# A gated recurrent block on one core: one scan for a pair's decays, tokens normalised sooner into three buffers, statistics joined on GpSimd, another order on TensorE around both norms of h

## The chip, the core and the metric

The kernel runs on one core of a Trainium2 chip, on its five engines: TensorE (PE, with its weight loads PEld), VectorE (DVE), ScalarE (ACT), GpSimd (POOL) and SyncE (SP, which here only issues DMAs). The metric is the device time of one execution in microseconds, as the median of several runs.

## The reference

The input x is (16, 512, 128): 16 sequences of 512 tokens. Cut to what matters:

```python
xn = layernorm(x)                                   # mean and variance of each token
def attn(x):                                        # x is xn here
    a = rmsnorm(x, norm1_w)
    z, xBC, dt_raw = split(a @ in_proj_w.T)         # 256, 288, 4
    xBC = silu(conv_b + causal_conv4(xBC, conv_w))
    u, B, C = split(xBC); B, C = B/|B|, C/|C|       # 256, 16, 16
    dt = softplus(dt_raw + dt_bias); A = exp(A_log)
    # per head and state, over the 512 steps of a sequence:
    #   S  = 1 / (1 + dt^2 A)
    #   w  = S * (w - dt*A*ys + dt*B*u);  ys = ys + dt*w;  o = ys . C
    out = (o + D*u) * silu(z)
    h = x + out @ out_proj_w.T
    hn = rmsnorm(h, norm2_w)
    return h + (silu(hn @ gate_w.T) * (hn @ up_w.T)) @ down_w.T
g = silu(int8_quantised_matmul(xn, weight_q, weight_scale) + bias)
result = x + attn(xn) * g
```

The step's 2x2 matrix has complex eigenvalues. The kernel therefore works with a running sum of ln(1 + dt^2 A) (the decays, summed anew in each chunk of 128 steps) and a running sum of angles, in turns, whose sines and cosines turn keys and queries; within a chunk the recurrence is then a masked product of scores, and between chunks a scan.

## The kernel before

**Tiling.** The sequences go in 8 pairs (PAIRS); a pair is T = 1024 tokens, NT = 8 tiles or chunks of P = 128, CB = 4 to a sequence. The 16 lanes of a head's state times 4 heads times 2 sequences fill the 128 partitions for all that is per step (dt, lg, sr, big, th, trig, kb, qm). The pairs run in a software pipeline, `stage(k, par)` for k = -1 to 7, each engine with its instructions in a fixed order written out by hand and semaphores between them. Stage k finishes pair k (scores, outputs, both norms of h, feed-forward, result), makes the scores' inputs of pair n = k + 1 (decays, angles, keys, queries, convolution of u), and normalises the tokens of pair k + 2; x of pair k + 3 is loaded (`load_x`) and its statistics taken. Stages 0 to 5 have all of this, stage 6 no pair to normalise, stage 7 only the end of the last pair.

**Steps that the change touches.** On VectorE: `token_stats` (L1026 bn_stats of eight tiles, L1031 eight bn_aggr), `shift_of_tokens` (L1045), `rms_normalise` (L1051, xr), `token_scales` (L1055 reduce, L1057 xscl of 8 elements, L1059), `quantise` (L1064), `sum_decays` (L1193, four scans, one a chunk), `angles` (L1207 turns the arctangents into turns, L1210 scans them), `add_mixer` (L1127, h into the buffer hx), `rms_normalise_h` (L1145), `keys` and `queries` (L1234, L1247), `convolve` (L1080, three taps to each half of u), `feed` (L1187). On ScalarE: `evacuate_quantised` (L874), `evacuate_keys` (L774), the exponentials of the decays (L802, L807), a table load and `half_angles` (L877, L879), `sines`, `chunk_decays` (L814), `squares` of h (L784), `last_tap` (L825), `normalise` (L896, xn from xa), `gate` (L970), `scale_quantised` (L796), `place_own_queries` (L820), `silu_u` (L901), `front_tokens` (L831), `evacuate_u` (L778), `front_tap` (L836), `silu_g` (L964). On GpSimd: `norm_factors` (L301 to L312), the differences of the decays (L334 to L345), `factors_of_h` (L319), the products for keys and queries (L359 to L372), scale and bias of g (L377, L379), and the result (L393, L395). On TensorE: `quantised_to_features` (L612), `outputs_from_state` (L509), `keys_to_tokens` (L454), `outputs_within` (L495), `output_projection` (L517), `project` (L405), `z_last` (L597), `normalised_to_features` (L547), `gate_up` (L532), `front_tokens` (L428), `u_to_tokens` (L449), `front_bc` and `front_dt` (L436, L442), `down` (L555).

**What sets the order.** An engine waits at an instruction until its semaphores are there, and everything behind it on that engine waits too. PSUM is five tiles, W0, W1, W2 (1024 columns), X and Y (512), so many waits are for a tile to be read. `sg` is one buffer: `gate(f)` waits for `feed(f - 1)`. The last lines of TensorE's stage are

```python
parts_in_place(n)            # waits for kc_in, qd_ready (place_own_queries), qc_ready
pe.wait_ge(uT_ready, 2 * n + 2)
pe.wait_ge(gsilu, 3 * k + 3)
down(k, 0)
scores(n, 0, 0)
down(k, 1)
```

and they stay as they are. SyncE's DMAs of a stage go in one queue, in the order xf, rt, kc, qf, xa, out; kc waits for `keys`, qf for `queries`.

## Time and profile before

| | |
|---|---|
| median of 3 runs | 464.62 us (462.94 to 464.74) |
| the profiled execution: its own time, its span | 462.95 us, 461.2 us |
| busy: PE, DVE, ACT, POOL | 404.0 (88%), 385.8 (84%), 324.4 (70%), 253.5 us (55%) |
| one stage in the middle | 51.3 us |

The span is the time between the first and the last instruction that the profile shows. A busy share is an average over stages with different limits; PE's includes time in which matmuls only overlap. Times in the rows are microseconds from the start of the span. The stage that the rows are taken from is that of k = 3, about 202.4 to 253.6 us; stages 1 to 5 repeat it within a few hundredths.

### The profile page before, as it was taken

To read this page: it belongs to the slowest core of one execution; us is meant where nothing else is said; L and a number is where in the kernel's file an instruction comes from. 1 tells how busy PE (TensorE), PEld (TensorE's weight loads), DVE (VectorE), ACT (ScalarE), POOL (GpSimd) and SP (SyncE) were. 2 spreads that over 40 slices of the span, in tenths; PEclk is the share of its full clock that TensorE was granted. 3 is DMA by queue.
4 is the path that set the end of the run, shared out by engine and by line. 5 is a ranking of instruction groups with operands and counts; after the bars stand their busy time and mean duration, and the time that the engine had idled before them with its cause. 6 is when DMAs were issued, how large, how long until landed. Compare 5 with 4: busy or idle time off the path is not lost.

```text
span 461.2 us, 12033 instructions
## 1 busy us (share of the span) xinstructions
PE 404.0 (88%) x4982; PEld 258.9 (56%) x4982; DVE 385.8 (84%) x604; ACT 324.4 (70%) x621; POOL 253.5 (55%) x221
## 2 busy tenths in 40 slices
PE   8724899989998989998999989998998998889876
PEld 3211475468644875467734874377644864377535
DVE  6888898899989998899979998899979898616433
ACT  2498887877689668877689668977689758620530
POOL 5152564756748484847739483848657523742260
PEclk9856899999999999999999999999999999989989
DMA  5104300502041031403041022303040123003001
GB/s 174 46 9 101 84 9 15 126 2 82 22 92 45 6 100 36 102 2 92 13 92 45 24 81 55 85 1 94 10 91 2 50 56 87 5 1 94 1 0 46
DMA packets 34118, 24.01 MB, mean 52 GB/s; under 512 B 4624, under 2 KB 29584, under 8 KB 34064
## 3 DMA queue, kind: packets, MB, share of 16 engines
q1 hardware_dynamic: 34064, 23.25, 19.2%
q8 instruction: 39, 0.64, 0.6%
q14 instruction: 15, 0.12, 0.1%
HBM read 9.87 MB, written 4.19 MB: 31 GB/s over the span
## 4 chain that ended last, share of the span: by engine, by line
DVE 45%; PE 19%; ACT 18%; issue 12%; POOL 3%; SPq 1%; DMA 1%; DVEq 0%; ACTq 0%; POOLq 0%
PE W L532 5%; PE W L555 4%; DVE gs L1091 4%; ACT xn L896 4%; DVE u L1109 3%; DVE u L1080 3%; DVE xscl L1057 3%; DVE xr L1051 3%; DVE bst L1026 2%; ACT hnx L784 2%; DVE th L1210 2%; DVE u L1119 2%; DVE bc L1169 2%; DVE big L1193 2%; DVE ff L1187 2%
## 5 line engine op out<-in xcount | busy, mean ns | idle before, releaser
L532 PE MATMUL W<-hnT,wgu 128*128 128x512 f32 (+1 forms) x192 | 90.9, 612 | 2.3 <-ACT hnT L788 1.4
L1080 DVE SCALAR_TENSOR_TENSOR u<-W,col,u 128x1018 f32<-128x1018 f32 (+2 forms) x48 | 61.3, 1276 | 5.0 <-ACT u L825 4.0
L532 PEld LDWEIGHTS W<-hnT,wgu 128*128 128x128 f32 (+1 forms) x192 | 32.9, 184 | 42.5 <-issue 33.3
L405 PE MATMUL W<-xrT,win 128*128 128x512 f32 x96 | 47.9, 624 | 4.2 <-DVE qm L1241 4.2
L555 PEld LDWEIGHTS W<-wd,ff 128*128 128x128 f32 (+1 forms) x384 | 44.0, 191 | 8.3 <-issue 6.6
L555 PE MATMUL W<-wd,ff 128*128 128x128 f32 (+1 forms) x384 | 46.8, 279 | 1.4 <-ACT uT L778 1.3
L319 POOL TENSOR_TENSOR hst<-hst,mhalf 128x4 f32<-128x4 f32 x16 | 17.6, 1098 | 54.6 <-ACT hnx L784 54.6
L393 POOL TENSOR_TENSOR g<-g,hx 128x512 f32<-128x512 f32 x14 | 16.6, 1183 | 46.7 <-DVE hx L1133 46.7
L1091 DVE TENSOR_TENSOR gs<-W,row 128x1024 f32<-128x1024 f32 x32 | 38.8, 1211 | 3.9 <-PE W L467 3.9
L495 PE MATMUL W<-gs,uT 128*64 128x128 f32 x512 | 35.3, 279 | 5.8 <-DVE u L1109 5.7
L970 ACT ACTIVATE sg<-W 128x1024 f32<-128x1024 f32 (+1 forms) x24 | 24.4, 1018 | 20.2 <-PE W L532 14.9
L359 POOL TENSOR_TENSOR ke<-kc,rt 128x1024 f32<-128x1024 f32 x8 | 15.8, 1970 | 37.6 <-issue 24.3
L467 PE MATMUL W<-qcb,kc 32*32 32x96 f32 (+3 forms) x2048 | 34.0, 235 | 0.0
L1187 DVE TENSOR_TENSOR ff<-sg,W 128x1024 f32<-128x1024 f32 (+1 forms) x23 | 27.8, 1209 | 6.5 <-PE W L532 6.5
L495 PEld LDWEIGHTS W<-gs,uT 128*64 128x64 f32 x512 | 27.4, 136 | 10.4 <-DVE u L1109 7.7
L467 PEld LDWEIGHTS W<-qcb,kc 32*32 32x32 f32 x2048 | 28.3, 104 | 6.2 <-issue 5.1
L405 PEld LDWEIGHTS W<-xrT,win 128*128 128x128 f32 x96 | 17.5, 197 | 25.2 <-issue 20.2
L369 POOL TENSOR_TENSOR qcb<-q,rt 128x768 f32<-128x768 f32 (+2 forms) x24 | 30.5, 1298 | 0.6
L1051 DVE TENSOR_TENSOR xr<-xn,st 128x1024 f32<-128x1024 f32 x8 | 16.0, 1996 | 11.2 <-ACT xn L896 10.7
L377 POOL TENSOR_TENSOR g<-g,row 128x1024 f32<-128x1024 f32 x8 | 18.9, 2362 | 9.9 <-ACT g L796 9.9
L784 ACT ACTIVATE hnx<-hx 128x129 f32<-128x129 f32 x64 | 19.0, 299 | 7.2 <-DVE hx L1127 7.2
L449 PE MATMUL W<-row,u 128*128 128x128 f32 x128 | 17.3, 294 | 6.4 <-ACT u L901 6.4
(165 smaller groups left out, 1001.3 us busy)
## 6 DMA issues: line engine op xcount, KB each, us to landing
xa<-in_x SPq DMA_DIRECT2D x8, 512.0 KB, 4.0
kc<-kk SPq DMA_DIRECT2D x32, 128.0 KB, 2.4
qf<-qq SPq DMA_DIRECT2D x32, 128.0 KB, 2.4
xf<-in_x SPq DMA_DIRECT2D x8, 512.0 KB, 5.4
out<-res SPq DMA_DIRECT2D x16, 256.0 KB, 2.9
rt<-rx SPq DMA_DIRECT2D x32, 24.0 KB, 1.8
row<-in_rows SPq DMA_DIRECT2D x1, 384.0 KB, 4.0
wgu<-in_w_gu SPq DMA_DIRECT2D x1, 352.0 KB, 3.5
```

Of the source, the lines that this page charges most:

```text
L369: TT(qc[:, :, i, SUB * (i + 1):].rearrange(blocks, t=SUB), q0b[:, :, i + 1:, :], later.unsqueeze(3).broadcast_to([P, NT, NSUB - 1 - i, SUB ...
L405: return mm(W[:, SEQ * b:SEQ * b + SEQ], w, xrT[:, par, b, TAPS - 1:], start=True, stop=True)
L467: last[e] = mm(W[s0:s0 + SUB, SEQ * e + P * j + s0:SEQ * e + P * j + P], kc[r, CB * b + j, s0:s0 + SUB], qc[r, CB * b + j, i, s0:], start= ...
L495: i_ = mm(W0[DH * e:DH * e + DH, SEQ * c_ + P * j:SEQ * c_ + P * j + P], uT[:, CB * b + j, DH * hh:DH * hh + DH], gs[:, hh, P * j:P * j + ...
L532: return mm(W[0:w, SEQ * b:SEQ * b + SEQ], wgu[:, which, P * f:P * f + w], hnT[:, SEQ * b:SEQ * b + SEQ], start=True, stop=True)
L555: i_ = mm(W0[:, P * j:P * j + P], ff[0:w, f, P * j:P * j + P], wd[0:w, f, :], start=(f == 0), stop=(f == 2))
L784: A(hnx[:, j, :], hx[:, j, :], ACT.Square, accum_out=hst[:, 0, j:j + 1]).then_inc(h_sq, 1)
L970: A(sg[0:w, :], (W0 if has_n or f == 0 else W2)[0:w, :], ACT.Silu).then_inc(gsilu, 1)
L1051: V.tensor_tensor(xr[:], xn[:, par], st[:, 4, :].unsqueeze(2).broadcast_to([P, NT, P]), ALU.mult).then_inc(xr_ready, 1)
L1080: V.scalar_tensor_tensor(uv, W[:].rearrange("p (b t) -> p b t", b=BP)[:, :, 0:SEQ - sh], c(C_CW + TAPS * c_ + i), uv, ALU.mult, ALU.add).t ...
L1091: V.tensor_tensor(gs[:, 2 * c_:2 * c_ + 2, :].rearrange("p e (c t) -> p (e c) t", t=P), chunks((W1, W2)[c_][:]), mask2, ALU.mult).then_inc ...
L1187: V.tensor_tensor(ff[0:w, f, :], sg[0:w, :], W[0:w, :], ALU.mult).then_inc(ff_ready, 1)
```

## The change

- **Decays.** `lg` becomes a view of `lgx` (128 x 4 x 129, a zero ahead of each chunk), and `sum_decays` becomes one scan over 516 elements with factors `resets` that are 0 at each chunk's start and 1 elsewhere, instead of four over 128.
- **Angles.** The factor that makes turns of arctangents moves from VectorE (L1207) to a Copy on ScalarE in `half_angles`.
- **Tokens.** xn has three buffers (`xnx`, one for each pair modulo 3), and h is added into the same buffer; hx is gone. ScalarE's `normalise(k + 2)` moves from behind `silu_z_last` to right behind `half_angles`. VectorE's `rms_normalise` moves from behind `feed(0)` to between the two halves of `rms_normalise_h`, with `keys` behind both; `token_scales` moves from behind `feed(2)` to behind `feed(0)`; `token_stats(k + 3)` stands right behind `feed(2)`.
- **Statistics.** From pair 1 on the eight bn_aggr and L1045 leave VectorE. GpSimd joins the halves of bn_stats (seven small operations), makes the factor and the shift in `norm_factors(k + 3)` behind the bias of g, and the factors of the rmsnorm in `rms_factors(k + 2)` where `norm_factors` stood.
- **TensorE.** `outputs_from_state(k, 0)` goes ahead of `quantised_to_features`; one half of the first projection of u goes behind `keys_to_tokens(k, 1)`; one `z_last` goes ahead of `output_projection(k, par, 1)`; the first `gate_up` is issued by halves; `front_tokens` goes ahead of `keys_to_tokens(n, 0)`.
- **ScalarE's order.** `last_tap(n, 0)` and the first copy of hnT go ahead of the table load; `chunk_decays` goes behind `silu_z_last`; `place_own_queries` goes from ahead of `silu_u(n, nxt, 1)` to behind `front_tap`.
- **SyncE.** `load_x(k + 3)` goes ahead of the DMAs of kc and qf.

```diff
+        xnx = sb("xnx", [P, 3, NT, P + 1])
+        lgx = sb("lgx", [P, CB, P + 1])
+        lg = lgx[:, :, 1:]
+        resets = sb("resets", [P, CB, P + 1])
...
                     lanes(rt, rx, lambda a, phase: a, rt_in)
+                    if has_load(k):
+                        load_x(k + 3)
...
+            def join_halves(m):
+                pool.wait_ge(stats, NT * (m + 1))
+                reused(pool, xn_ready, NT * m)
+                even, odd = bst[:, :, 0:3], bst[:, :, 3:6]
+                TT(mv[:, :, 0], even[:, :, 1], odd[:, :, 1], ALU.add).then_inc(halves, 1)
+                TT(mv[:, :, 1], even[:, :, 1], odd[:, :, 1], ALU.subtract).then_inc(halves, 1)
+                TT(mv[:, :, 2], even[:, :, 2], odd[:, :, 2], ALU.add).then_inc(halves, 1)
+                pool.wait_ge(halves, 3 * m)
+                TT(mv[:, :, 0:3:2], mv[:, :, 0:3:2], part[:, 0:2, :].rearrange("p i c -> p c i"), ALU.mult).then_inc(joined, 1)
+                TT(mv[:, :, 1], mv[:, :, 1], mv[:, :, 1], ALU.mult).then_inc(joined, 1)
+                pool.wait_ge(joined, 4 * m - 2)
+                TT(mv[:, :, 1], mv[:, :, 1], part[:, 2, :], ALU.mult).then_inc(joined, 1)
+                pool.wait_ge(joined, 4 * m - 1)
+                TT(mv[:, :, 1], mv[:, :, 1], mv[:, :, 2], ALU.add).then_inc(joined, 1)
+                pool.wait_ge(joined, 4 * m)
...
+                if m:
+                    TT(st[:, 6, :], mv[:, :, 0], st[:, 1, :], ALU.mult).then_inc(shift, 1)
+
+            def rms_factors(m):
+                reused(pool, xr_ready, m)
...
                     TT(g[:], g[:], row[:, R_BIAS, :].unsqueeze(1).broadcast_to([P, NT, P]), ALU.add).then_inc(g_bias, 1)
+                    if has_load(k):
+                        norm_factors(k + 3)
...
+                outputs_from_state(k, 0)
                 if has_n:
                     quantised_to_features(n)
-                outputs_from_state(k, 0)
-                if has_n:
                     pe.wait_ge(xqT_ready, n + 1)
...
                 keys_to_tokens(k, 1)
+                if has_n:
+                    pe.wait_ge(gs_ready, NH * (2 * k + 1) + 2)
+                    project_sequence(W1, win[:, DI:DI + P], nxt, 0)
...
-                project(W1, win[:, DI:DI + P], nxt, u_mm)
+                project_sequence(W1, win[:, DI:DI + P], nxt, 1).then_inc(u_mm, 1)
+                pe.wait_ge(state, 2 * k + 2)
+                z_last(n, nxt, 0, X[:])
...
+                pe.wait_ge(hnT_ready, 2 * k + 1)
+                gate_up_sequence(k, W0, 0, 0, 0)
                 normalised_to_features(k, W0[:, SEQ:T], 1)
-                gate_up(k, W0, 0, 0)
                 pe.wait_ge(sz_ready, 3 * n + 1)
-                gate_up(k, W2, 1, 0)
+                gate_up_sequence(k, W2, 1, 0, 0)
+                pe.wait_ge(hnT_ready, 2 * k + 2)
+                gate_up_sequence(k, W0, 0, 0, 1).then_inc(gu_mm, 1)
+                gate_up_sequence(k, W2, 1, 0, 1).then_inc(gu_mm, 1)
...
                 A(sr[:], sr[:], ACT.Arctan).then_inc(atan, 1)
+                act.wait_ge(atan, n + 1)
+                A(sr[:], sr[:], ACT.Copy, scale=2.0 / TWO_PI).then_inc(turns, 1)
...
-                place_own_queries(n)
-                evacuate_keys(n, 0)
                 silu_u(n, nxt, 1)
                 if has_norm(k):
                     front_tokens(k + 2, par, W0)
+                evacuate_keys(n, 0)
                 evacuate_u(n, 0, W1)
                 evacuate_u(n, 1, W2)
                 if has_norm(k):
                     front_tap(k + 2)
-                    silu_g()
+                place_own_queries(n)
+                silu_g()
...
-                    for j in range(CB):
-                        i_ = V.tensor_tensor_scan(big[:, j, 1:], ones[:, 0:P], lg[:, P * j:P * j + P], 0.0, ALU.mult, ALU.add)
-                    i_.then_inc(big_ready, 1)
+                    V.tensor_tensor_scan(big[:].rearrange(flat), resets[:].rearrange(flat), lgx[:].rearrange(flat), 0.0,
+                                         ALU.mult, ALU.add).then_inc(big_ready, 1)
...
                 rms_normalise_h(k, 0)
                 if has_norm(k):
-                    shift_of_tokens(k + 2)
+                    rms_normalise(k + 2)
+                rms_normalise_h(k, 1)
                 keys()
-                rms_normalise_h(k, 1)
                 queries()
                 convolve(n, nxt, 0, W1)
                 feed(0)
                 if has_norm(k):
-                    rms_normalise(k + 2, par)
+                    token_scales(k + 2)
```

## Rows read from the trace of the kernel before

**Rows 1.** The page's part 4: the chain that ended last, by engine.

```profile
DVE 45%; PE 19%; ACT 18%; issue 12%; POOL 3%; SPq 1%; DMA 1%; DVEq 0%; ACTq 0%; POOLq 0%
```

**Rows 2.** Busy time by stretch: length, PE, PEld, DVE, ACT, POOL, clock, DMA.

```profile
202.40:253.60 51.20, 47.59 (x622) 31.21 (x620) 47.58 (x74) 40.33 (x79) 32.35 (x26) 1.00 0.21 55
```

**Rows 3.** Timeline of PE, stage 3: start, length, instructions, idle time before.

```profile
203.13 2.94 PE L555 MATMUL W<-wd,ff 128*128 128x128 f32 x24
...
215.83 0.62 PE L612 MATMUL Y<-identb,xq 128*128 128x128 bf16 x8
216.38 0.92 PE L509 MATMUL W<-q,sbd 32*64 32x128 f32 x24
217.56 0.55 PE L454 MATMUL Y<-row,ke 128*128 128x128 f32 x3 [0.27 <-ACT xqT L874]
219.19 1.09 PE L495 MATMUL W<-gs,uT 128*64 128x128 f32 x16 [1.08 <-DVE u L1109]
...
227.75 2.05 PE L517 MATMUL W<-wo,u 128*128 128x128 f32 x16 [0.35 <-DVE u L1119]
...
253.34 1.08 PE L442 MATMUL X<-xrT,wrep 128*64 128x512 f32 x4
```

**Rows 4.** Timeline of ACT, stage 3.

```profile
218.15 0.49 ACT L774 ACTIVATE keT<-Y 128x384 f32<-128x384 f32 x1 [0.64 <-PE Y L454]
...
221.06 0.63 ACT L879 ACTIVATE sr<-sr 128x512 f32<-128x512 f32 x1
...
248.43 1.06 ACT L820 ACTIVATE qcb<-qf 128x1024 f32<-128x1024 f32 x1
...
249.75 1.07 ACT L901 ACTIVATE u<-u 128x1024 f32<-128x1024 f32 x1
250.69 1.09 ACT L831 ACTIVATE xrT<-W 128x512 f32<-128x512 f32 x2
252.00 1.94 ACT L778 ACTIVATE uT<-W 128x1024 f32<-128x1024 f32 x2 [0.22 <-PE W L449]
253.82 0.57 ACT L836 ACTIVATE bc<-Y,col 128x256 f32<-128x256 f32 x1
```

**Rows 5.** Timeline of DVE, stage 3.

```profile
213.25 2.33 DVE L1193 TENSOR_TENSOR_SCAN big<-ones,lg 128x128 f32<-128x128 f32 x4
...
222.31 0.41 DVE L1207 TENSOR_SCALAR sr<-sr 128x512 f32<-128x512 f32 x1
222.75 1.23 DVE L1210 TENSOR_TENSOR_SCAN th<-ones,sr 128x512 f32<-128x512 f32 x1
...
233.54 0.69 DVE L1145 TENSOR_TENSOR hnx<-hx,hst 128x512 f32<-128x512 f32 x1 [0.90 <-POOL hst L319]
...
241.88 2.01 DVE L1051 TENSOR_TENSOR xr<-xn,st 128x1024 f32<-128x1024 f32 x1 [1.56 <-ACT xn L896]
...
246.33 2.59 DVE L1080 SCALAR_TENSOR_TENSOR u<-W,col,u 128x1020 f32<-128x1020 f32 x2
...
251.21 2.25 DVE L1057 TENSOR_SCALAR xscl<-st 128x8 f32<-128x8 f32 x1
```

**Rows 6.** All of L1057: ns shortest/median/longest, first and last start.

```profile
L1057 DVE TENSOR_SCALAR xscl<-st x8: 171/2246/2268, 14.3 to 353.8; 128x8 f32<-128x8 f32 x8
```

**Rows 7.** Timeline of POOL, stage 3.

```profile
219.40 0.20 POOL L301 TENSOR_TENSOR st<-mv,eps 128x8 f32<-128x8 f32 x1
219.68 3.09 POOL L303 TENSOR_TENSOR st<-st,mhalf 128x8 f32<-128x8 f32 x1
...
240.89 1.91 POOL L364 TENSOR_TENSOR q<-qf,rt 128x1024 f32<-128x1024 f32 x1 [1.99 <-DMA qf<-qq]
...
251.07 2.37 POOL L379 TENSOR_TENSOR g<-g,row 128x1024 f32<-128x1024 f32 x1
```

**Rows 8.** Stage 6: timeline of PE.

```profile
404.01 3.62 PE L449 MATMUL W<-row,u 128*128 128x128 f32 x16 [1.66 <-ACT u L901]
```

**Rows 9.** Stage 6: busy time by stretch, columns as in rows 2.

```profile
405.00:406.00 1.00, 1.00 (x7) 1.00 (x6) 0.00 (x0) 0.04 (x1) 1.00 (x1) 0.50 0.00 0
```

More of the change, by code:

```diff
@@ L112, in build @@
         bst = sb("bst", [P, NT, 6])
-        mv = sb("mv", [P, NT, 2])
-        xscl = sb("xscl", [P, 2, NT])
+        mv = sb("mv", [P, NT, 3])
+        xscl = sb("xscl", [P, 3, NT])
         st = sb("st", [P, 8, NT])
@@ L202, in build @@
         LATER = SEM_DMA * len(later_loads)
-        POOL_SET_FIRST = 9
+        POOL_SET_FIRST = 13
         def c(k, n=1):
@@ L326, in stage @@
                 if not has_cur(k):
-                    norm_factors(k + 2)
+                    norm_factors(1)
                 if has_next(k):
@@ L345, in stage @@
                     nc.gpsimd.tensor_scalar(rx[:, :, MID:OWN], rx[:, :, MID:OWN], 0.0, None, ALU.min).then_inc(block_diff, 1)
-                    if has_cur(k) and has_norm(k):
-                        norm_factors(k + 2)
+                    if has_norm(k):
+                        rms_factors(k + 2)
                 if has_cur(k):
@@ L373, in stage @@
                        ALU.mult).then_inc(q0_ready, 1)
+                    if not has_cur(k):
+                        norm_factors(2)
                 if has_cur(k):
@@ L732, in stage @@
                 gate_up(k, W2, 1, 2)
+                if has_norm(k):
+                    pe.wait_ge(gsilu, 3 * k + 3)
+                    front_tokens(k + 2, W0)
                 pe.wait_ge(ke_ready, n + 1)
@@ L926, in first_stage @@
                 chunk_decays(0)
-                normalise(1, 1)
+                normalise(1)
                 act.preload_act_table_set("silu_and_others")
@@ L957, in stage @@
                     half_angles(n)
+                    if has_norm(k):
+                        normalise(k + 2)
                     sines(n, True)
-                    chunk_decays(n)
                 squares(k, 0)
@@ L983, in stage @@
                     return
+                last_tap(n, 0, nxt)
+                squares(k, 1)
+                evacuate_hnT(k, W0[:, 0:SEQ], 0)
                 act.preload_act_table_set("silu_and_others")
-                squares(k, 1)
-                last_tap(n, 0, nxt)
-                evacuate_hnT(k, W0[:, 0:SEQ], 0)
                 silu_z(n, W2)
                 evacuate_hnT(k, W0[:, SEQ:T], 1)
-                gate(0)
                 silu_z_last(n, 0, X[:])
                 silu_z_last(n, 1, Y[:])
-                if has_norm(k):
-                    normalise(k + 2, par)
+                chunk_decays(n)
+                gate(0)
                 gate(1)
                 last_tap(n, 1, nxt)
-                scale_quantised(k, par, 0)
+                scale_quantised(k, 0)
                 silu_u(n, nxt, 0)
                 gate(2)
-                scale_quantised(k, par, 1)
-                place_own_queries(n)
-                evacuate_keys(n, 0)
+                scale_quantised(k, 1)
                 silu_u(n, nxt, 1)
@@ L1023, in token_stats, with normalise, rms_normalise @@
                 dve.wait_ge(xa_in, SEM_DMA * (m + 1))
[L1024 removed]
+                if m == 1:
+                    dve.wait_ge(mean_var, NT)
+                elif m:
+                    dve.wait_ge(halves, 3 * (m - 1))
                 for j in range(NT):
                     V.bn_stats(bst[:, j, :], xa[:, j, :]).then_inc(stats, 1)
[L1027 to L1047 removed]
+                if m == 0:
+                    dve.wait_ge(stats, NT)
+                    V.memset(turn[:], 0.0)
+                    for j in range(NT):
+                        V.bn_aggr(mv[:, j, 0:2], bst[:, j, :]).then_inc(mean_var, 1)
+            def normalise(m):
+                dve.wait_ge(rstd, m + 1)
+                for j in range(NT):
+                    V.tensor_scalar(xn_of(m)[:, j, :], xa[:, j, :], mv[:, j, 0:1], st[:, 1, j:j + 1], ALU.subtract,
+                                    ALU.mult).then_inc(xn_ready, 1)
+            def rms_normalise(m):
                 dve.wait_ge(xn_ready, NT * (m + 1))
@@ L1156, in _ @@
             V.tensor_copy(wq[:], wq8[:].bitcast(I8)).then_inc(act_set, 1)
-            normalise(0, 0)
-            rms_normalise(0, 0)
+            normalise(0)
+            rms_normalise(0)
             dve.wait_ge(ones_set, 1)
-            dve.wait_ge(act_set, 6)
-            token_scales(0, 0)
+            dve.wait_ge(act_set, 7)
+            token_scales(0)
             def front(m):
@@ L1269, in stage @@
                     queries()
-                    rms_normalise(1, 1)
+                    rms_normalise(1)
                     convolve(0, 0, 1, W2)
                     front(1)
-                    token_scales(1, 1)
+                    token_scales(1)
                     token_stats(2)
-                    quantise(1, 1)
+                    quantise(1)
                     mask_scores(0, 0, 0)
```

121 lines of the change are left out of this document (51 added, 70 removed).

## The prediction

> **What bounds the kernel now.** I read first the page's chain [rows 1]: VectorE carries 45% of it, TensorE and ScalarE share the rest. That invites "take work off VectorE". The second view, busy time by stretch, warns against it [rows 2]: in the 51.2 us of stage 3 VectorE is busy 47.58 us and TensorE 47.59 us. Both are nearly full, so what leaves VectorE is worth at most TensorE's own idle time, 51.2 - 47.6 = 3.6 us a stage, and only where VectorE ends TensorE's waits. The third view, TensorE's timeline, shows these waits [rows 3]: 0.27 for xqT, 1.08 and 0.35 us for VectorE's u. From `down` at 203.13 to L612 at 215.83 it has none: 12.7 us in which a faster VectorE buys nothing. The next `down` starts when L442 ends, 253.34 + 1.01 = 254.35, so the period of this stage is 51.22 us. The reader should then look at VectorE's idle time [rows 5]: 0.90 us for GpSimd's norm factor, 1.56 us for ScalarE's xn; and at two instructions that are far longer than their work: xscl of 8 elements takes 2.25 us, and xr 2.01.
>
> **VectorE's work.** Off it go eight bn_aggr and the shift (timeline 204.01 to 204.7, about 0.8 us), L1207 0.44 (222.31 to the scan at 222.75) [rows 5]. The four scans of decays take 2.33 us, but the first stands while GpSimd's L395 runs; a scan of 512 takes 1.23 [rows 5], so one scan of 516 costs 1.24, and if it too must wait for that operation to end it ends where the four did (within 0.1). xscl: its shortest is 171 ns, its median 2246 [rows 6]; in stage 3 it ends at 253.46, with GpSimd's L379 at 251.07 + 2.37 = 253.44 [rows 7]. So it stands for that operation, and beside an idle GpSimd it costs 0.2. xr ends at 243.89, 1.1 us after L364 ends at 242.80: the same. In all about 0.8 + 0.44 + 0 to 1.1 + 2.05 + 0.9 = 4.2 to 5.3 us of VectorE's time a stage. If all reached the end, the gain would be TensorE's 3.6 us of idle time at most; what follows is why I think almost none does.
>
> The Trainium skill (SBUF — State Buffer, Who interferes with whom) says that VectorE and GpSimd share a port pair as an exclusive lock, and that an instruction of VectorE with two inputs in SBUF, or in a two-port mode, waits for a GpSimd instruction that reads SBUF. The rows of xscl and xr agree. By that rule the saving is one of place and not of work: xscl moves to a place where GpSimd works on the queries. That speaks against the change, and is priced below from rows.
>
> **From `down` to the angles, on stage 3's clock, `down` at 203.13.** TensorE runs without a wait to 215.83 as before. Then L509 goes first (its spacing 0.87, to 216.70), then L612 (0.62, to 217.32). ScalarE's xqT takes 1.02 and ends at 218.38, where L509 no longer covers it: TensorE idles 1.05 instead of 0.27. `keys_to_tokens` starts at 218.40 instead of 217.56, 0.84 late. The half projection behind it (half of a 1.9 us `project`, 0.9) fills the 1.08 us before L495: 218.95 + 0.9 = 219.85, against 219.19, with 0.9 of work done: 0.25 us won there. But ScalarE's chain hangs on the keys: keT 218.99 (218.15 before [rows 4]), decays, table load, arctangent at 221.06 + 0.84 = 221.90, ended 222.53. There comes the Copy, no row of before but the shape of L879: 0.63 [rows 4]; below by L1207's 0.41, above by 0.75 for a 512-element operation with a column. I take 0.63. The angle scan starts at 223.21 instead of 222.75, **0.46 late**, on a VectorE that now waits for it. The spare VectorE time ends in this wait. Everything up to `squares` follows at +0.46; `normalise`, 8 x 0.39 = 3.1 us, stands between the Copy and the sines but ends at 226.3, the sines at 228.6, `squares(k, 0)` at 228.80: just covered.
>
> **Around both norms.** Before: squares, table load 1.30, squares. Now `last_tap` 1.09 stands there: -0.2. xr (1.14) runs in the 0.90 us wait, and its end pushes GpSimd's second factor 0.1. hn1 starts at 233.54 + 0.46 - 0.2 + 0.1 = 233.9. Behind it now come `keys` 1.14, `queries` 1.14 and the three taps 3.84, where `keys` lay in the wait before: `feed(0)` starts at 240.6 instead of 239.1. TensorE reaches the point ahead of `quantised_branch` nearly 1 us sooner (one `z_last` of 0.9 moved out), and gives it back in the wait for u_conv. `feed(0)` ends 241.8, `gate(1)` waits for sg and takes 1.03, `last_tap` 1.2: tap 0 at 244.1, before 244.01. So the 1.56 us of idle time and xr's 2.01 that VectorE lost there are replaced by `keys`, the later hn1 and two ScalarE instructions in series. token_scales, 1.14 + 0.2 + 0.2, is hidden in that wait, with 0.7 us to spare. feed 1 and two taps follow: the taps start at 246.4, 246.33 before [rows 5].
>
> **The end of the stage.** The taps end at 249.0. `silu_u` starts at once, 249.03, instead of 249.75, since own queries and keys are no longer ahead: 0.72 won. TensorE could then reach the end of `front_dt` at 253.6, 0.75 before 254.35. But `parts_in_place` still waits for own queries, which ScalarE now does last. Its chain by starts in rows 4: silu 0.94, xrT 0.98, keT 0.37, uT 1.82, tap 0.45, own queries 1.07 with its end: 5.63. 249.03 + 5.63 = 254.66, `down` at 254.68 instead of 254.35: **+0.3 us a stage**. Behind that wait stand `down`, the scores, and by them VectorE's add_down. Moving `front_tokens` ahead of the keys changes nothing: both lie ahead of u_ready. `load_x` sooner costs nothing: SyncE waits for xn until about 226.3, kc is not asked before 235.7.
>
> **GpSimd.** kk is ready 3.07 us later (235.7), so L364 starts between 242.5 and 243.96 instead of 240.89. From L364's start to g_bias it is 253.44 - 240.89 = 12.55, less the 0.86 that xr took of it: g_bias at 254.2 to 255.6, and silu_g after. Then `norm_factors`: seven joins by L301's spacing 0.28 = 2.0, the sum 0.28, the power 1.65 (its first-stage length) to 3.09 [rows 7], the shift 0.3: 4.2 to 5.7. Then four result operations of 5.4, differences 2.66 + 1.2: the last ends at 267.7 to 270.6 by these bounds; ScalarE needs it at 218.99 + 0.95 + 0.38 + 51.5 = 271.8 less at most 1.2 us for port waits. Covered by 0 to 3 us, so 0 in the sum; if the cover is gone up to 0.75 a stage.
>
> **Sum.** Six stages (0 to 5) x 0.33 = +2.0. Stage 6: own queries is no longer ahead of silu_u, so TensorE's idle of 1.66 us [rows 8] shrinks by 0.8. There its clock fell (0.50 granted, 16 transposes in 3.62 us against 1.97 in other stages [rows 8, 9]); the gain is between 0 and 1.8, I take 0.9. Start: bn_aggr and xscl where VectorE is late to the first masks, 0 to 0.7, I take 0.3. +2.0 - 0.9 - 0.3 = +0.8: 462.95 becomes 463.7, which against the median of 464.62 (the profiled one is the lowest) is **465.2**.
>
> **Rivals.**
> *The freed VectorE time reaches the end.* For it: rows 1, and 4 to 5 us less VectorE work. If the chain from the angles comes to silu_u 0.8 us or more sooner than I add up, own queries end by `front_dt`, and each stage gains 0.75 (to 1.0). 6 x 0.75 + 0.9 + 0.3 = 5.7: 459. It decides once `down` starts before 254.35. Against it: the 0.46 and the serial sg chain.
> *A port or GpSimd takes the place.* xscl at 243 meets L364 if that starts by then: up to 1.9 less the spare 0.7, about 0.7 to 1.2 a stage; or g_bias and the joins come late, up to 0.75. With one of them, 6 x 0.7 = 4.2 more: 469.5.
> *The clock falls.* TensorE idles 1.05 us ahead of `down`, after transposes. Stage 6 halves the clock after 1.66, stage 3 doesn't after 1.08. If it fell, 24 matmuls of 2.94 take twice that: 6 x 2 to 3 = 12 to 18: about 479.
>
> **How the numbers follow.** Forecast 0.42: its own range 462 to 468. Freed time 0.33, port or GpSimd 0.20, clock 0.05. A measurement here tells about 0.5%, 2.3 us. Faster: 0.30 + 0.04 of the forecast = 0.34; slower 0.17 + 0.05 + 0.08 = 0.30; same 0.36. The range takes in the first two rivals with their bounds, not the clock: 458 to 471.
>
> **What would show it.** VectorE busy about 43 us in stage 3 and idle ahead of L1210's scan; TensorE idle 1.0 ahead of L454 and 1.0 ahead of `down`, released by ScalarE's own queries; hn1 some 0.3 later against `down`; xscl 0.2 us; GpSimd's L334 not waited for by ScalarE. Wrong would be: xscl over 1 us, PEclk under 1 in a middle stage, or own queries done before `front_dt`.

## The result, and the profile after

The changed kernel takes **474.83 us** (median of four executions, 469.27 to 477.61), and the kernel before, on the same chip, 463.78. The ratio is 1.016, 95% interval 1.011 to 1.021: **slower by 1.6%**. The forecast was 465.2 us in a range of 458 to 471 (its own terms, 464.62 + 0.8, give 465.4), with a chance of 0.30 for slower by over 0.5%. Two of the four executions ran at a lower granted clock and are left out of the ratio, as such executions are in every ratio below, while the medians are of all. The profiled execution took 472.8 us with a span of 471.0, against 462.95 and 461.2: 9.8 us more.

One number has to be read with the clock beside it. Every execution has a mean granted clock of its own, 0.95 to 0.974, in all kernels here alike. I fitted the times of 181 executions of these kernels with one constant for each kernel and one slope for all: 0.01 more of mean clock goes with 3.35 us less (residual 0.95 us). "At equal clock" below is the kernel's constant, at a clock of 0.963: before 464.5 (0.1), after 472.8 (0.5), so **+8.3**. It describes the spread and doesn't explain it, but it makes medians from different jobs comparable: the kernel before comes to 464.3 to 464.7 in each of its four jobs. What a kernel gains or loses by the clock itself is largely taken out of its constant.

Where the 9.8 us lie, cut at the starts of `down`:

| | before | after | forecast | measured |
|---|---|---|---|---|
| to the first `down` | 100.54 | 105.24 | 0.0 | +4.70 |
| five stages, `down` to `down` | 256.37 | 261.20 | +1.65 | +4.83 |
| stage 6 | 52.03 | 50.80 | -0.9 | -1.23 |
| its `down` to the end | 52.26 | 53.76 | 0 | +1.50 |

The first line of the forecast is its -0.3 for the start and +0.33 for stage 0. A row's period is the stage between two starts of `down`, so the five are stages 1 to 5. The five periods after are 52.68, 52.53, 51.73, 52.12 and 52.14; before all five lie between 51.22 and 51.31. The working was done on stage 3 alone, and that is the stage that came out shortest.

First the page, part 4. The shares of the chain add up to 26% only, so it is not to be compared with [rows 1], which covers the whole; I use it for nothing further.

```profile
PE 13%; DVE 6%; ACT 5%; issue 2%; POOL 0%; DVEq 0%
```

Busy time in stage 3, `down` at 210.45 (columns as in [rows 2]). VectorE fell from 47.58 to 44.42 us. TensorE idles 51.70 - 48.04 = 3.7 us, as before (3.6): the idle time has moved, it has not gone.

```profile
209.70:261.40 51.70, 48.04 (x620) 31.18 (x620) 44.42 (x60) 40.79 (x80) 28.75 (x32) 1.00 0.22 55
```

TensorE in stage 3, to be held against [rows 3].

```profile
223.22 0.92 PE L553 MATMUL W<-q,sbd 32*64 32x128 f32 x24
224.07 0.62 PE L656 MATMUL Y<-identb,xq 128*128 128x128 bf16 x8
225.80 0.55 PE L498 MATMUL Y<-row,ke 128*128 128x128 f32 x3 [1.11 <-ACT xqT L923]
226.19 1.02 PE L449 MATMUL W<-xrT,win 128*128 128x512 f32 x2
...
235.62 2.05 PE L561 MATMUL W<-wo,u 128*128 128x128 f32 x16 [0.29 <-DVE u L1170]
...
257.56 1.97 PE L493 MATMUL W<-row,u 128*128 128x128 f32 x16 [0.44 <-ACT u L954]
...
260.03 1.08 PE L486 MATMUL X<-xrT,wrep 128*64 128x512 f32 x4
262.18 2.02 PE L599 MATMUL W<-wd,ff 128*128 128x128 f32 x16 [1.07 <-ACT qcb L869]
```

The two new waits of the forecast are there: 1.11 ahead of the keys' turning (forecast 1.05) and 1.07 ahead of `down` (1.05). ScalarE's end of the stage, to be held against [rows 4], is the chain as it was added up, from `silu_u` to own queries:

```profile
256.44 1.06 ACT L954 ACTIVATE u<-u 128x1024 f32<-128x1024 f32 x1 [0.41 <-DVE u L1131]
257.41 1.07 ACT L880 ACTIVATE xrT<-W 128x512 f32<-128x512 f32 x2
258.36 0.49 ACT L823 ACTIVATE keT<-Y 128x384 f32<-128x384 f32 x1
258.73 1.95 ACT L827 ACTIVATE uT<-W 128x1024 f32<-128x1024 f32 x2
260.54 0.60 ACT L885 ACTIVATE bc<-Y,col 128x256 f32<-128x256 f32 x1
260.99 1.09 ACT L869 ACTIVATE qcb<-qf 128x1024 f32<-128x1024 f32 x1
```

256.44 to 262.08 is 5.64 (forecast 5.63). VectorE, to be held against [rows 5], first in stage 3 and then, from 300.78 on, at the same place in stage 4 (between xscl and the first tap stands the reciprocal, 0.20 us):

```profile
220.53 1.80 DVE L1242 TENSOR_TENSOR_SCAN big<-resets,lgx 128x516 f32<-128x516 f32 x1
...
230.63 1.23 DVE L1257 TENSOR_TENSOR_SCAN th<-ones,sr 128x512 f32<-128x512 f32 x1 [0.38 <-ACT sr L930]
...
239.22 1.22 DVE L1100 TENSOR_TENSOR xr<-xnx,st 128x1024 f32<-128x1024 f32 x1
241.34 0.69 DVE L1194 TENSOR_TENSOR hnx<-xnx,hst 128x512 f32<-128x512 f32 x1 [0.90 <-POOL hst L358]
...
250.41 0.31 DVE L1106 TENSOR_SCALAR xscl<-st 128x8 f32<-128x8 f32 x1
251.50 1.28 DVE L1131 SCALAR_TENSOR_TENSOR u<-W,col,u 128x1018 f32<-128x1018 f32 x1 [0.54 <-ACT u L874]
...
300.78 1.21 DVE L1104 TENSOR_REDUCE st<-xnx 128x8 f32<-128x1024 f32 x1
302.03 1.49 DVE L1106 TENSOR_SCALAR xscl<-st 128x8 f32<-128x8 f32 x1
303.67 1.23 DVE L1131 SCALAR_TENSOR_TENSOR u<-W,col,u 128x1018 f32<-128x1018 f32 x1
```

In stage 3 the first tap waits 0.54 for ScalarE, and xscl has time to spare. In stage 4 it waits for nobody but follows xscl, whose 8 columns take 1.49 us. GpSimd and SyncE's queue tell why (first GpSimd in stages 3 and 4, then SyncE):

```profile
251.23 1.91 POOL L404 TENSOR_TENSOR q<-qf,rt 128x1024 f32<-128x1024 f32 x1 [0.54 <-DMA qf<-qq]
...
301.58 1.91 POOL L404 TENSOR_TENSOR q<-qf,rt 128x1024 f32<-128x1024 f32 x1 [0.55 <-DMA qf<-qq]
```

```profile
243.19 3.64 SPq L266 DMA_DIRECT2D kc<-kk  x4
246.88 2.53 SPq L266 DMA_DIRECT2D qf<-qq  x4
...
294.81 2.38 SPq L266 DMA_DIRECT2D kc<-kk  x4
297.23 2.53 SPq L266 DMA_DIRECT2D qf<-qq  x4
```

xscl ends at 303.52 and L404 at 303.49: it stands for that operation, as it stood for L379 before. In stage 3 kc's four transfers held the queue 3.64 us instead of 2.38, L404 began only at 251.23, and xscl was done at 250.72. What the late tap costs is read on TensorE, which waits for `feed(1)` ahead of the last block of the feed-forward: 0.14 us in stage 3 and, in stage 4,

```profile
306.08 1.96 PE L576 MATMUL W<-hnT,wgu 128*96 128x512 f32 x4 [0.65 <-DVE ff L1237]
```

In stages 0 to 5 this wait is 0.65, 0.62, 1.01, 0.14, 0.65 and 0.67 us. Over 0.14 that is 2.9 us in sum. All of xscl, then, next to [rows 6]:

```profile
L1106 DVE TENSOR_SCALAR xscl<-st x8: 171/1478/1850, 14.5 to 354.1; 128x8 f32<-128x8 f32 x8
```

The start is the largest line of the table. SyncE after (before, kc was issued at 38.93 and qf at 41.36, and the load of tokens came behind both at 43.93):

```profile
41.70 0.38 SPq L257 DMA_DIRECT2D xa<-in_x  x1
42.13 2.51 SPq L266 DMA_DIRECT2D kc<-kk  x4
44.68 2.52 SPq L266 DMA_DIRECT2D qf<-qq  x4
```

and TensorE after; before, the first scores (53.30) and the first state terms (57.96) came 3.5 and 2.1 us sooner:

```profile
56.83 1.06 PE L511 MATMUL W<-qcb,kc 32*32 32x128 f32 x64 [1.91 <-POOL qcb L409]
...
60.06 0.87 PE L524 MATMUL X<-uT,keT 128*32 128x64 f32 x24 [0.49 <-DVE dt L1225]
```

Last, stage 6 [rows 8, 9]. The turning of u now runs at the full clock, and it is `down` that finds 0.50 (24 matmuls in 4.54 us instead of 2.94):

```profile
413.13 1.97 PE L493 MATMUL W<-row,u 128*128 128x128 f32 x16 [0.86 <-ACT u L954]
417.24 4.54 PE L599 MATMUL W<-wd,ff 128*128 128x128 f32 x24 [2.14 <-ACT qcb L869]
```

```profile
418.00:419.00 1.00, 1.00 (x6) 1.00 (x6) 0.00 (x0) 0.08 (x1) 0.00 (x0) 0.50 0.00 0
```

### The profile page after: what moved, and what is told of

It reads as the page before. It is cut to its first block and busy times, and to the rows that moved or that the text cites. A ratio compares the mean times of both kernels' runs of the same rounds, so it can differ in the third digit from the quotient of the medians.

```text
span 471.0 us, 11990 instructions
## 1 busy us (share of the span) xinstructions
PE 407.6 (87%) x4982; PEld 260.3 (55%) x4982; DVE 371.2 (79%) x503; ACT 328.6 (70%) x629; POOL 246.8 (52%) x281
## 5 line engine op out<-in xcount | busy, mean ns | idle before, releaser
L576 PE MATMUL W<-hnT,wgu 128*128 128x512 f32 (+1 forms) x192 | 93.0, 617 | 8.3 <-DVE ff L1237 3.6
L599 PE MATMUL W<-wd,ff 128*128 128x128 f32 (+1 forms) x384 | 48.3, 284 | 8.7 <-ACT qcb L869 8.6
L599 PEld LDWEIGHTS W<-wd,ff 128*128 128x128 f32 (+1 forms) x384 | 45.6, 197 | 15.6 <-issue 13.9
L449 PE MATMUL W<-xrT,win 128*128 128x512 f32 x96 | 49.6, 630 | 4.5 <-DVE qm L1288 4.5
L539 PE MATMUL W<-gs,uT 128*64 128x128 f32 x512 | 36.2, 284 | 0.6 <-DVE u L1160 0.4
L437 POOL TENSOR_TENSOR g<-g,xnx 128x512 f32<-128x512 f32 x14 | 16.6, 1187 | 26.8 <-DVE xnx L1182 26.8
L409 POOL TENSOR_TENSOR qcb<-q,rt 128x768 f32<-128x768 f32 (+2 forms) x24 | 25.8, 1102 | 0.6
L1219 DVE SCALAR_TENSOR_TENSOR bc<-Y,col,bc 128x256 f32<-128x256 f32 x24 | 11.6, 484 | 17.5 <-ACT bc L885 16.9
L833 ACT ACTIVATE hnx<-xnx 128x129 f32<-128x129 f32 x64 | 18.9, 299 | 6.5 <-DVE xnx L1176 5.8
L1160 DVE SCALAR_TENSOR_TENSOR u<-u,col,W 128x512 f32<-128x512 f32 x32 | 22.3, 739 | 0.2 <-PE W L553 0.2
L949 ACT ACTIVATE xnx<-xa,st 128x128 f32<-128x128 f32 x56 | 22.2, 479 | 0.0
```

What stands on the lines that cost most here:

```text
L409: TT(qc[:, :, i, SUB * (i + 1):].rearrange(blocks, t=SUB), q0b[:, :, i + 1:, :], later.unsqueeze(3).broadcast_to([P, NT, NSUB - 1 - i, SUB ...
L449: return mm(W[:, SEQ * b:SEQ * b + SEQ], w, xrT[:, par, b, TAPS - 1:], start=True, stop=True)
L539: i_ = mm(W0[DH * e:DH * e + DH, SEQ * c_ + P * j:SEQ * c_ + P * j + P], uT[:, CB * b + j, DH * hh:DH * hh + DH], gs[:, hh, P * j:P * j + ...
L576: return mm(W[0:w, SEQ * b:SEQ * b + SEQ], wgu[:, which, P * f:P * f + w], hnT[:, SEQ * b:SEQ * b + SEQ], start=True, stop=True)
L599: i_ = mm(W0[:, P * j:P * j + P], ff[0:w, f, P * j:P * j + P], wd[0:w, f, :], start=(f == 0), stop=(f == 2))
L949: A(xn_of(m)[:, j, :], xa[:, j, :], ACT.Identity, bias=st[:, 6, j:j + 1], scale=st[:, 1, j:j + 1]).then_inc(xn_ready, 1)
```

## The experiments

| run | median us | ratio to before, 95% | at equal clock | against |
|---|---|---|---|---|
| the changed kernel | 474.83 | 1.011 to 1.021 | 472.8 | before +8.3 |
| e1, load behind kc and qf in the first stage | 472.19 | 1.009 to 1.024 | 472.3 | after -0.5 |
| e2, own queries waited for behind `down` | 465.34 | 0.998 to 1.008 | 465.2 | after -7.6 |
| e3, token scales behind feed(2) | 469.72 | 1.005 to 1.023 | 471.0 | after -1.8 |
| e4, e1 + e2 + e3 | 461.62 | 0.990 to 0.997 | 461.0 | after -11.8 |
| f5, turning of xq first again, alone | 467.67 | 1.001 to 1.008 | 466.6 | after -6.2 |
| g1, matmuls in the gap before `down` | 474.07 | 1.007 to 1.021 | 474.1 | after +1.3 |
| g2, own queries sooner on ScalarE | 468.13 | 1.007 to 1.016 | 469.2 | after -3.6 |
| h3, e2 + f5 | 458.48 | 0.986 to 0.993 | 459.3 | after -13.5 |
| h1, e4 with the load early | 463.0 | 0.994 to 1.000 | 462.0 | e4 +0.9 |
| h2, e4 with the scales early | 466.15 | 1.002 to 1.007 | 464.1 | e4 +3.0 |
| f1, e4 with the turns on VectorE | 465.06 | 0.982 to 0.998 | 461.2 | e4 +0.1 |
| f2, e4 + f5 | 455.5 | 0.972 to 0.984 | 454.5 | e4 -6.6 |
| f3, e4 with keys between the norms | 460.05 | 0.980 to 0.993 | 458.1 | e4 -3.0 |
| f4, e4 with four scans | 463.8 | 0.994 to 1.000 | 461.0 | e4 0.0 |
| f6, f1 + f2 + f3 | 456.08 | 0.976 to 0.984 | 454.7 | f2 +0.2 |

A constant is uncertain by 0.3 to 0.5 us, a difference of two by 0.4 to 0.7 (one standard error).

**Three steps made late again, each alone and together.** e1:

```diff
-                    if has_load(k):
+                    if has_load(k) and has_cur(k):
                         load_x(k + 3)
...
                     lanes(qf, qq, lambda a, phase: a[:, phase].rearrange("p (c t) -> p c t", t=P), qf_in)
+                    if not has_cur(k):
+                        load_x(k + 3)
```

> In stage -1 alone load_x(2) goes back behind the DMAs of kc and qf. My theory: in the changed kernel these DMAs stand behind load_x's wait for the tokens of pair 1, which ScalarE normalises only after the sines there, so kc is issued at 42.1 us instead of 38.9 and the first scores come 3.5 us later. It expects L404 at 46 instead of 50.6, the first scores at about 53.3, and the first down about 4 us sooner (101 to 102 instead of 105.2), the rest unchanged: span about 467. Rival (the joins on GpSimd, or the statistics, make the start late): no more than 0.5 us.

The first scores went back to 54.02, but the state terms only to 58.69, for another wait stood behind:

```profile
54.02 1.06 PE L513 MATMUL W<-qcb,kc 32*32 32x128 f32 x64
...
58.69 0.54 PE L526 MATMUL X<-uT,keT 128*32 128x64 f32 x24 [1.68 <-DVE dt L1227]
```

That profiled execution then ran its stretch from 60 to 75 at a clock of 0.54, so its first `down` (108.04) says nothing. Over all profiles: the first state terms lie at 59.2 to 61.3 in the eight kernels with the load early (mean 60.2) and at 57.8 to 58.9 in the eight with it late (mean 58.3), so the load's place costs 1.9 us there. Of that -0.5 and, by h1, 0.9 came out at the end. With these intervals 1.9 and 0.9 can't be told apart for certain; the 4 us that had been expected of e1 it is not, and its rival's "no more than 0.5" can't be told from what came.

e2:

```diff
-                parts_in_place(n)
                 pe.wait_ge(uT_ready, 2 * n + 2)
                 pe.wait_ge(gsilu, 3 * k + 3)
                 down(k, 0)
+                parts_in_place(n)
                 scores(n, 0, 0)
```

> The waits of parts_in_place (own queries among them) go from ahead of down(k, 0) to behind it. My theory: TensorE's 1.07 us ahead of down in stages 0 to 5 and 2.14 us in stage 6 go away, as does the fall of the clock in stage 6's down (1.6 us): -6.4 - 2.1 - 1.6 = about -10 us, if all of it reaches the end; span 461 to 463. Rival: the next wait (own queries is only covered by down, 2.9 us; or VectorE's front, or the keys chain) takes half of it: 466. If the gap is not what counts: no change.

The wait for own queries is gone in every stage, and in stages 0 to 5 nothing came in its place; in stage 6 TensorE then waits 1.16 us there for uT, as it did in the kernel before (1.3). -7.6 came, of the 10 that the theory had. The groups of `down`, busy time and idle time before it, first of the changed kernel:

```profile
L599 PE MATMUL W<-wd,ff 128*128 128x128 f32 (+1 forms) x384 | 48.3, 284 | 8.7 <-ACT qcb L869 8.6
```

and of e2, by form:

```profile
L599 PE MATMUL W<-wd,ff 128*128 128x128 f32 x256 | 40.6, 281 | 1.3 <-ACT uT L827 1.2
...
L599 PE MATMUL W<-wd,ff 96*128 96x128 f32 x128 | 24.7, 274 | 0.0
```

8.7 - 1.3 = 7.4 of idle time gone, 7.6 of time gained. The full clock in `down` of stage 6 comes on top in this profile. e2 is no undoing: the kernel before had this wait at the same place on TensorE. There it cost nothing, since ScalarE placed own queries early.

e3 takes `token_scales(k + 2)` from behind `feed(0)` to behind `feed(2)`.

> token_scales goes from behind feed(0) to behind feed(2), where VectorE waits 2.08 us for front_tap. My theory: xscl then no longer stands for GpSimd's L404 ahead of tap 0 (1.5 us long in five of six stages, tap 0 late by 0.6): five stages shorter by 0.5 to 0.6, about -3 us; stage 3, where xscl took 0.31, stays at 51.7. xscl itself may take 2 us behind feed(2), but in front of a wait. Rival: 2.08 us don't hold reduce, xscl and the reciprocal (1.14 + up to 2.3 + 0.2), so front comes late; then no gain or up to 1 us a stage lost.

xscl is back to 0.28 in four of five stages, TensorE's wait for `feed(1)` to 0.14 in all, and the last two periods are 51.62 against 52.12 and 52.14: 0.5 each. Stage 2 gains 0.58. Stages 1 (+0.05) and 3 (+0.3) gain nothing; in stage 3 xscl takes 1.47 at its new place. So -1.8 came, of about 3 expected.

> All three edits together: if each is a cause of its own, the gains add, -4 -10 -3 = -17 from the changed kernel: span about 454 to 456, some 6 us under the kernel before. If one hides another, the sum comes out 3 to 5 us short: 458 to 460.

Together 11.8, against 9.9 for the sum of the three and 17 expected. Taken back one at a time from e4 (h1 and h2, below), the load and the scales are worth 0.9 and 3.0, and 7.6 + 0.9 + 3.0 = 11.5.

**The order on TensorE.** f5 takes nothing but this back in the changed kernel; f2 does it on e4:

```diff
-                outputs_from_state(k, 0)
                 if has_n:
                     quantised_to_features(n)
+                outputs_from_state(k, 0)
+                if has_n:
                     pe.wait_ge(xqT_ready, n + 1)
```

> The changed kernel with one thing undone: the normalised tokens are turned on TensorE ahead of the outputs from the running state again, as before the change; the rest, with its waits for own queries and token scales, stays. Theory A, after the measurement of the same edit on top of the three late steps (1.1 us a stage there): the order of these two steps costs about 0.8 us a stage in the changed kernel itself, since the keys are back 0.84 sooner; 465 to 468 us. Theory B, the prediction's pricing (0.46 on the angle scan, of which half comes through because the tokens of the sequence hide the rest): 470 to 471. Theory C: the own queries set the start of the down projection whatever the keys do: 472 to 473.

> On top of e4: quantised_to_features goes back ahead of outputs_from_state(k, 0). My theory: TensorE's idle time ahead of L498 shrinks from 1.11 to 0.27 us, keys_to_tokens and with it the chain to the angles come 0.84 sooner; the half project behind it then ends before VectorE's u is there, so TensorE waits there instead. The angle scan comes 0.5 to 0.8 sooner and so does the stage: -3 to -5 us against e4. Rival: the order doesn't matter since something else ends last at the scan: within 1 us of e4.

-6.2 and -6.6, over the seven stages that have this step. In the profiles the periods 1 to 5 are shorter by 0.70 in the mean (f5 against the changed kernel) and by 0.86 (f2 against e4). The cleanest pair is h3 against e2, below, where each of the five is shorter by 0.83 to 0.97, in the mean 0.87, and the angle scan comes 0.84 to 0.95 sooner. So the 0.84 by which the keys came late arrives whole at the end of the stage. f5's wait for xqT is 0.27 again, as in [rows 3], and `keys_to_tokens` starts one us sooner behind the scores:

```profile
219.35 0.62 PE L656 MATMUL Y<-identb,xq 128*128 128x128 bf16 x8
219.90 0.92 PE L553 MATMUL W<-q,sbd 32*64 32x128 f32 x24
221.08 0.55 PE L498 MATMUL Y<-row,ke 128*128 128x128 f32 x3 [0.27 <-ACT xqT L924]
```

The angle scan starts 19.2 us after `down` instead of 20.1 in its last stage, and this arrives at the next `down` (51.27 against 52.14).

**Is it one loss or two?** h3 holds both edits and no other.

> The changed kernel with two things only: the wait for own queries behind the first half of the down projection, and the normalised tokens turned on TensorE ahead of the outputs from the state. Alone they gave -7.5 and -6.2. Theory A, two losses one behind the other in each stage: 458.5 to 460 at an equal mean clock. Theory B, one loss: 464.5 to 466.

-13.5, where the two alone gave -7.6 and -6.2: two losses, one behind the other in each stage. 459.3 is already 5.2 under the kernel before.

**The scales and the load again, from the other side.**

> The kernel with the three late steps, with the load of tokens ahead of the keys' transfers in the first stage again, as the change has it. Theory A: the load costs what it moves the first state terms by (1.7 us in the mean of the profiles: 59.9 with it early, 58.2 with it late), and shows in full once nothing else is late: 462.5 to 463 at an equal mean clock. Theory B: it costs 0.5, as alone: 461.5. Theory C, it was 3 or more by the two transfers' 4.7 us: 464 or more.

> The kernel with the three late steps, with the token scales ahead of the feed-forward's second block again. Theory A: the port's wait (1.5 us for 8 columns where the keys' product on GpSimd runs) costs the 0.4 to 0.6 a stage that the first tap comes late: 463.5 to 464 at an equal mean clock. Theory B: 1.8 in sum as alone: 462.8. Theory C: it costs nothing once own queries don't set the down projection: 461.

h1 came out between its theories A and B. h2 lost 3.0, its theory A, and more than e3 had won. TensorE's waits for `feed(1)` are those of the changed kernel again, 2.9 in sum over 0.14. Its five periods are 51.70, 51.81, 50.69, 51.05 and 51.01; in the third xscl took 0.17, in the others 1.49 to 1.84. The one in stage 4:

```profile
294.59 1.21 DVE L1106 TENSOR_REDUCE st<-xnx 128x8 f32<-128x1024 f32 x1
295.83 1.53 DVE L1108 TENSOR_SCALAR xscl<-st 128x8 f32<-128x8 f32 x1
```

**Own queries sooner on ScalarE** (g2): their copy at its old place ahead of the second `silu_u`, TensorE's order as changed.

> The changed kernel with ScalarE's copy of own queries back at its old place, ahead of the second half's silu of u, keys and u copies; TensorE's order unchanged. The copy takes 1.09 us. Theory A, the prediction's: the copy only changes its place in one chain of ScalarE, so what the wait ahead of the down projection loses (1.07) comes back as a later silu of u ahead of the turning of u, and the time is 471 to 473. Theory B: the silu of u has slack here, and most of the 1.07 us is gained in each stage and the sixth stage's clock as well, as by moving the wait: 466 to 468.

-3.6, between the two theories. What is won ahead of `down` comes back in part as the wait for `silu_u`, in each stage 0.86 instead of 0.44. Stage 4 of g2:

```profile
307.01 1.97 PE L493 MATMUL W<-row,u 128*128 128x128 f32 x16 [0.86 <-ACT u L954]
...
310.49 1.72 PE L599 MATMUL W<-wd,ff 128*128 128x128 f32 x13
```

**The clock.** g1 put one or two spare matmuls into TensorE's idle time ahead of `down`, two in stage 6:

```diff
-                parts_in_place(n)
                 pe.wait_ge(uT_ready, 2 * n + 2)
                 pe.wait_ge(gsilu, 3 * k + 3)
+                keep_busy(W0[:, 0:SEQ], 1 if has_norm(k) else 2)
+                parts_in_place(n)
                 down(k, 0)
```

> The changed kernel with dummy matmuls (0.9 us in stages 0 to 5, 1.8 us in stage 6) in TensorE's gap ahead of down; their results are overwritten, nothing else changes. If the gap costs only its own length, the stages stay at 52.1 to 52.7 us. My theory of the clock: it fell in stage 6's down after the gap of 2.14 us (24 matmuls in 4.54 us for 2.92); with the gap filled down takes 2.9, -1.6 us; in stages 0 to 5, where the clock stayed at 1.00 after 1.07 us, nothing changes. Total -1 to -2 against the changed kernel at equal mean clock, and fewer of the long executions. If the gaps of 1.07 us matter too in the executions without a trace: -3 or more in the median.

`down` of stage 6 ran at the full clock in this profile, but the time didn't fall: +1.3 at equal clock, a measure that would hide a gain by the clock, and 474.07 against 474.83 in the medians, where 1.6 would be hard to tell from the spread (470.2 to 478.9). Nor is the fall bound to the gap: f5 has the same 2.14 us ahead of that `down` and keeps the full clock (23 matmuls in 2.81):

```profile
410.43 2.81 PE L599 MATMUL W<-wd,ff 128*128 128x128 f32 x23 [2.14 <-ACT qcb L870]
```

**The edits that the forecast had priced near nothing.** f1 takes the turns' scaling back to VectorE, f4 the four scans.

> On top of e4: the factor that makes turns goes back from ScalarE's Copy (0.66 us) to VectorE (0.44). My theory: it lies on the chain arctangent to angle scan, VectorE waits there, so each stage gains 0.2 us and the scan starts 0.2 sooner after the arctangent; and normalise ends 0.6 sooner on ScalarE: -1.4 us against e4, 0 to -2. Rival (the copy relieves a full VectorE): +0.4 us a stage, +3.

> The kernel with the three late steps, but the one scan of 516 columns replaced by four scans of 129 as before the change. Theory A, the prediction's (the four cost little more in sum by the rows, and VectorE has a gap behind them): 461 to 462, no difference. Theory B, one scan frees 0.5 us or more a stage of the chain to the angles: 464 or more.

Neither changes the time (+0.1, where -1.4 had been expected, and 0.0). With the scaling on VectorE the angle scan starts 4.23 us behind the keys' evacuation, with it on ScalarE 4.24. In the kernel before it was 4.61 in stages 2 to 5, since VectorE got there late.

**Keys between the two norms of h** (f3), as in the kernel before, with `rms_normalise(k + 2)` behind `feed(0)`:

```diff
                 rms_normalise_h(k, 0)
-                if has_norm(k):
-                    rms_normalise(k + 2)
-                rms_normalise_h(k, 1)
                 keys()
+                rms_normalise_h(k, 1)
                 queries()
...
                 feed(0)
+                if has_norm(k):
+                    rms_normalise(k + 2)
```

> On top of e4: VectorE's order around the norms of h as before (keys between the two halves, xr behind feed(0)). My theory: the three taps of the first half and feed(0) start 1.14 us sooner, since keys fills the wait for GpSimd's factor, and xr now stands in VectorE's wait for tap 0; gate(1), last_tap and all behind them come up to 1.1 sooner: -0.7 to -1.1 a stage, -4 to -6 us against e4. xr may stand for a GpSimd operation there (up to 1 us), but has 2 us of wait to stand in. Rival: TensorE is the bound by now and takes at most 0.3 a stage: -2.

> The three late steps (load behind in the first stage, own queries' wait behind the down projection, token scales behind the third block of the feed-forward), with the turns on VectorE, the normalised tokens turned ahead of the outputs from the state, and the keys between the two norms of h with the next tokens' scaling behind the first feed-forward block. If the gains of the parts add (-6.5 and -3.0 at an equal mean clock, 0 for the turns) it takes 451 to 453 us; if the two free the same wait, no less than 454.5. Each is under the kernel before by 2% or more.

Alone it gives 3.0, under the 4 to 6 expected; in f6, together with f2 and f1, nothing. That the two free the same wait isn't shown, and the profile of f6 points elsewhere: in its stages 3 to 5 the angle scan starts 4.9 us behind the keys' evacuation instead of 4.24, and TensorE waits 0.5 us for VectorE's u ahead of `outputs_within`. VectorE is late there again, as in the kernel before. Whether f3's order or f1's turns do it no run tells, as f2 + f3 without f1 wasn't built. f6 has `feed(0)` at 36.2 us behind `down` and its periods are 50.01 to 50.18; f2, with the order of the change around the norms, has 49.65 to 49.89 in its last four. f2 and f6 are the fastest kernels of the study and can't be told apart (0.2 us); f2 is 1.6 to 2.8% under the kernel before.

## Why the prediction was wrong

**Bounds and mechanism: right.** TensorE is full, and of VectorE's 3.2 us a stage only 0.37 reached the angle scan (4.61 to 4.24 us behind the keys' evacuation), less than what the later keys took. "VectorE busy about 43 us" was 44.42, "TensorE idle 1.0 ahead of L454 and 1.0 ahead of `down`" 1.11 and 1.07, the Copy 0.63, the chain of ScalarE 5.64 for 5.63. Stage 3 came to 51.73 for 51.55. That it came so close is in part luck, as the first failed step shows.

**What the order on TensorE costs: right in place, and understated as a warning.** The prediction let 0.84 shrink to 0.46 at the angle scan (the turns left VectorE there) and netted it with the other terms of a stage. As a term of its own it is worth 0.7 to 0.9 a stage (f5, f2, h3), the whole 0.84: nothing behind the keys had slack. The angle scan itself came 0.56 later in stage 3, for 0.46. The half projection that was to "win 0.25" won nothing that shows.

**The wait for own queries: right, and it was the largest single lever.** +1.05 of idle time was forecast, and 6 x 1.07 + (2.14 - 1.16) = 7.4 is what e2 gave back. The sum took it as the price of the 0.72 won at `silu_u`, correctly; that a later wait on TensorE would make it vanish I didn't see.

**First step that failed: "token_scales ... is hidden in that wait, with 0.7 us to spare."** It is in stage 3, and in no other. L404 starts with qf's landing; where kc's transfers take 2.38 us, L404 begins just ahead of xscl, and its 1.91 us pass ahead of the first tap. The forecast had that as a rival, "xscl at 243 meets L364", at 0.7 to 1.2 a stage with a chance of 0.20. It came true in four of the five stages and in stage 0: by TensorE's wait for `feed(1)` it cost 0.5 us a stage, 0.87 in stage 2, and 2.9 in sum, where the sum of the forecast had 0. Its price was a little high, its chance far too low: the start of L364 had been bounded as 242.5 to 243.96, xscl stood at 243, and two starts that close are no "covered". The trace of before would have told more, for the rows' stage isn't like the others here. Of the four transfers of qf in stages 3 and 4 of the kernel before:

```profile
235.39 3.67 SPq L258 DMA_DIRECT2D qf<-qq  x4
...
286.61 2.39 SPq L258 DMA_DIRECT2D qf<-qq  x4
```

So L364 starts 37.76 us behind `down` in stage 3 and 36.47 to 36.51 in stages 1, 2, 4 and 5; "repeat it within a few hundredths" doesn't hold for it. 36.5 + 3.07 is 39.6 behind `down`, 242.7 on stage 3's clock: ahead of xscl at 243, with its whole 1.91 us. After the change it is 39.40 to 39.95 in these four stages, each time ahead of xscl. In stage 3 a long transfer (kc's, 3.64) let xscl through, and that is the luck in 51.73: the stages beside it came to 52.53 and 52.12. In twelve of the sixteen kernels with the change or parts of it kc's transfers took 2.9 to 3.9 us in stage 3; why in that one isn't shown.

The Trainium skill (SBUF — State Buffer, Who interferes with whom) says of a VectorE instruction in a two-port mode that whichever of the two engines issues first gets the pair it shares with GpSimd for its whole instruction. The trace agrees: where L404 started first, xscl ended within 0.03 us of L404's end. Which mode xscl ran in no run shows.

**Second step: "`load_x` sooner costs nothing."** It was argued on stage 3, where kc isn't asked for 9 us, and not in the stage that fills the pipeline: there kc went out 3.2 us later and the first state terms 2.1 later. The forecast for the start, -0.3, had no term of the queue at all. Of the +4.70 at the first `down`, 2.1 is this by that profile, and the runs make it 0.5 to 0.9 at the end. The other 2.60 come between state terms and `down`: a stage's usual 0.97 after against before, and a granted clock of 0.91 instead of 1.00 from 60 to 75 us. In the profiles of these kernels that clock lies anywhere from 0.50 to 1.00, with the load early (0.50 to 1.00) and late (0.54 to 1.00), so I count this part as chance of the profile; with one profile of each kernel it isn't shown.

**Third: the end.** Stage 6 itself was mis-sized by 0.3 only. But its `down` ran at half the clock, 1.6 us, where the sum had counted the fall of [rows 8] as partly won. In this profile the fall moved from one place to another instead of going away; f5 with the same gap kept the full clock there, so this term is in part chance.

**The account at equal clock.** +8.3 measured, +0.8 forecast. The scales ahead of the first tap take 2.9 of the 7.5 between by TensorE's waits (3.0 by h2, 1.8 by e3), the load 0.5 to 0.9. Stage 3 itself was 0.18 over the forecast, about 1 over six stages. The rest, some 2.6 to 4 us, is not settled: the profile has 0.6 more in period 1, where xqT comes 14.74 us behind `down` instead of 14.15 to 14.27, and 1.5 at the end, which is the 1.6 of `down` at half the clock and so a matter of the clock that the fit takes out. No run isolates these.

**And the gain?** f2 stands 10.0 us under the kernel before at equal clock. It holds the change but for the order on TensorE, the two steps that e1 and e3 move, and the wait that e2 moves. The freed VectorE time and the earlier `silu_u` were worth something; three orders of steps and the wait for own queries spent it again. How the 10.0 divide among the parts of the change isn't shown: no part was tried on the kernel before. e2's edit alone would have little to win there, since in stages 0 to 5 TensorE has no idle time ahead of `down`.

## What to carry to other kernels

Read each moved step in the stage that fills the pipeline and in more than one steady stage: a cover that holds by 0.2 us in one stage is no cover. When a step is put later on one engine, look for the wait on it that another engine makes earlier than it needs to; moving that wait behind the next block of work was worth 7.6 us here. Read a row in several stages before a bound is built on it: the one that the cover rested on was 1.3 us late in its stage alone. A short instruction that has to wait for another engine's long one costs what is left of it, so place it where the other engine is idle and not where there is a gap on its own.
